# Local attention with two stage orders swapped, and a state space preamble written as one program

**Profiler page.** One profiled execution on the slowest core, in us unless ns is written; L12 is line 12 of the kernel. 1 busy time (PEld: TensorE's weight loads), 2 busy tenths in 40 slices (PEclk: granted clock), 3 DMA queues, 4 the chain that ended last, 5 costly groups with the idle time before them and its releaser, 6 DMA issues. The chain is left out here.

```text
span 2977.7 us, 46092 instructions
## 1 busy us (share of the span) xinstructions
PE 2379.4 (80%) x14122; PEld 1162.6 (39%) x14170; DVE 1978.6 (66%) x3016; ACT 1327.7 (45%) x2837; POOL 1018.4 (34%) x790
## 2 busy tenths in 40 slices
PE   6499999995699999665577777847888787888877
PEld 3144444432443333221123323225555543555543
DVE  6777777763444444558898988956777535777733
ACT  3266666664322222214454554525555423555522
POOL 3311111110100000204565666636666324666611
PEclk9799999998699999887799999978999898999999
DMA  4300000000000000000000000010111000111101
GB/s 144 82 20 26 22 22 23 26 18 1 11 0 0 0 0 0 0 0 0 0 1 1 0 0 0 0 60 22 27 26 26 19 0 11 26 26 25 26 6 28
DMA packets 45027, 54.15 MB, mean 18 GB/s; under 512 B 8400, under 2 KB 36048, under 8 KB 44496
## 3 DMA queue, kind: packets, MB, share of 16 engines
q1 hardware_dynamic: 44880, 52.26, 6.5%
HBM read 25.63 MB, written 9.44 MB: 12 GB/s over the span
## 5 line engine op out<-in xcount | busy, mean ns | idle before, releaser
L786 DVE TENSOR_REDUCE at_pm<-ps 128x1 f32<-128x512 f32 (+3 forms) x768 | 391.9, 553 | 126.1 <-PE ps L617 79.8
L753 ACT ACTIVATE at_p<-ps 128x512 f32<-128x512 f32 (+3 forms) x768 | 350.5, 488 | 193.0 <-PE ps L639 146.2
L1483 POOL TENSOR_TENSOR sc_seen<-hT 128x1024 f32<-128x1024 f32 x128 | 300.9, 2351 | 184.3 <-DVE hT L1539 158.9
L1539 DVE TENSOR_TENSOR_SCAN hT<-sc_decay,ps 128x1024 f32<-128x1024 f32 x128 | 292.7, 2287 | 19.3 <-ACT sc_decay L1447 12.5
L1384 PE MATMUL ps<-sc_seen,ident 128*128 128x512 f32 x512 | 265.3, 643 | 36.3 <-POOL sc_seen L1483 27.3
L617 PE MATMUL ps<-at_k,at_q 125*128 125x512 bf16 (+3 forms) x768 | 251.4, 330 | 42.5 <-DMA at_k<-qk_parts 33.8
L636 PE MATMUL ps<-at_q,at_k 128*128 128x512 bf16 (+3 forms) x720 | 234.6, 327 | 17.4 <-ACT at_p L753 6.9
L1103 ACT ACTIVATE mi_gate<-ps,w_odd 128x512 f32<-128x512 f32 (+1 forms) x136 | 93.6, 689 | 331.4 <-PE ps L1062 315.1
L1698 POOL TENSOR_TENSOR la_t<-la_t 128x1024 f32<-128x1024 f32 x64 | 150.4, 2350 | 243.3 <-DVE la_t L1946 243.3
L1452 ACT ACTIVATE hT<-ps 128x1024 f32<-128x1024 f32 x128 | 131.1, 1024 | 220.2 <-POOL sc_seen L1483 122.1
L1860 ACT ACTIVATE la_p<-ps,la_nm 128x128 f32<-128x128 f32 x512 | 182.5, 382 | 92.7 <-DVE la_nm L1918 92.7
(11 more groups left out here) (289 smaller groups left out, 4980.9 us busy)
## 6 DMA issues: line engine op xcount, KB each, us to landing
la_vs<-la_v SPq DMA_DIRECT2D x128, 128.0 KB, 2.3
qk_parts<-pj_piece SPq DMA_DIRECT2D x56, 128.0 KB, 2.4
w_odd<-in_w_l1f SPq DMA_DIRECT2D x1, 4361.0 KB, 13.2
at_k<-qk_parts SPq DMA_DIRECT2D x32, 128.0 KB
w_odd<-in_w_l0f SPq DMA_DIRECT2D x1, 3313.5 KB, 16.1
at_q<-qk_parts SPq DMA_DIRECT2D x32, 96.0 KB
resid<-in_x SPq DMA_DIRECT2D x4, 512.0 KB, 7.3
at_q<-qk_parts SPq DMA_DIRECT2D x32, 64.0 KB
```

The lines of the kernel that those rows point to most:

```text
L753: nc.scalar.activation(probs[pv_of(c, kt) % 3][:, h, lo:CH], ps[:, BANK_S2 + u % 2, 0:CH - lo], ACT.Exp, scale=HD0 ** -0.5).then_inc(p_rea ...
L786: nc.vector.tensor_reduce(part_max[side][:, c, h * TPC + qt % TPC, k0 // CH:k0 // CH + 1], ps[:, BANK_S1 + u % SCORES, 0:n], axis=AX.X, op ...
L1483: nc.gpsimd.tensor_tensor(seen[n % 2][:, :], state[n % 2], c_rows[n % 2], ALU.mult).then_inc(weighed, 1)
L1539: nc.vector.tensor_tensor_scan(state[n % 2], decay[n % 2][:, :], flat(BANK_PUSH), 0.0, ALU.mult, ALU.add).then_inc(scanned, 1)
```

**Starting point.**

| what | value |
|---|---|
| time, median of 3 runs | 2983.28 us (2979.46 to 2987.12) |
| profiled execution, time and span | 2979.54 us, span 2977.7 us |
| first product of `scan_inputs` to last addition of `steps` | 1260.34 to 1433.92 us of the span |
| `steps`: starts of one chunk's polynomial to the next, settled | 10.56 us, mean of two (1397.36 to 1418.48) |
| `steps`: ScalarE's first chunk to its second (Abs, Relu, Exp, Ln) | 4.45 us (1343.84, 1348.29) |
| local attention: maxima of one round to the next | 10.69 us (2597.19, 2607.88), 64 rounds |
| 1264 to 1300 us: TensorE busy, granted clock | 25.92 of 36 us, 0.90 |
| 1336 to 1430 us: TensorE busy, granted clock | 40.02 of 94 us, 0.66 |
| 2480 to 2825 us (second attention layer): TensorE, VectorE, GpSimd busy, clock | 284.21, 257.62, 218.48 of 345 us, 0.97 |

**Computes.**

```python
# state space layer, inputs of the scan
xz = einsum('bld,ed->ble', x, W_in); x_ssm, z = split(xz, 2)      # 2 x 256 features
B_mat, C_mat = x_ssm @ W_B, x_ssm @ W_C                            # 16 states each
dt = softplus(einsum('bld,ed->ble', x_ssm, W_dt) + b_dt)
y  = selective_scan(x_ssm, A, B_mat, C_mat, dt) + x_ssm * D; y = y * silu(z)
...
# local attention, 8 heads of 64, windows of 64 looking one window back
q, k, v = split(shift_token(x) @ wqkv, 3)
q, k = rotary_xpos(l2norm(q) * qs, l2norm(k) * ksc)
x = x + softmax(mask(q @ k.T * 8)) @ v @ wo
```

**Patch.**

`scan_inputs` and `steps` become one program, unrolled. TensorE makes x and z of chunk c+1 ahead of the B and C product of chunk c, which has two banks in turn; the step size products follow with no barrier. The cutting of B and C takes five VectorE operations a chunk in place of eight. Of the polynomial's five VectorE operations the first becomes a Square on ScalarE, and the intermediate results lie in PSUM instead of SBUF. In local attention one stage moves in GpSimd's order and one in VectorE's.

```diff
 def state_space(nc, dram, g):
         scan_inputs(nc, dram, g, t)
-        steps(nc, g, t)
         scan(nc, g, t)
...
+        fixing = lambda c: ps[:, BANK_F + 2 * (c % 2):BANK_F + 2 * (c % 2) + 2, :]
...
             def _(pe):
+                for c in range(NCH):
+                    enter(c)
+                    if c:
+                        b_and_c(c - 1)
+                b_and_c(NCH - 1)
+                for c in range(NCH):
+                    step_size(c)
...
             def _(act):
+                def logs(c):
+                    side = c % 2
+                    act.wait_ge(e_done, c + 1)
+                    if c < 2:
+                        act.wait_ge(cut, NCUT * NCH)
+                    nc.scalar.activation(fixing(c), e[side][:, :, :], ACT.Square, bias=third[:, 0:1]).then_inc(squared, 1)
+                    if c >= 2:
+                        act.wait_ge(added, 2 * (c - 1))
+                    nc.scalar.activation(log[side][:, :, :], e[side][:, :, :], ACT.Ln, bias=1.0).then_inc(log_done, 1)
+                for c in range(NCH):
+                    read(c)
+                    decay(c)
+                    logs(c)
...
             def _(dve):
+                def pieces(c):
+                    dve.wait_ge(bc_ready, c + 1)
+                    src, left = ps[0:96, BANK_BC + c % 2, :], rest[c % 2]
+                    n = NCUT * c
+                    nc.vector.tensor_copy(t["bc"][0:96, at(c)], src).then_inc(cut, 1)
+                    dve.wait_ge(cut, n + 1)
+                    nc.vector.tensor_tensor(left[:, :], src, t["bc"][0:96, at(c)], ALU.subtract).then_inc(cut, 1)
+                    dve.wait_ge(cut, n + 2)
+                    nc.vector.tensor_copy(t["bc"][0:64, at(c)], left[0:64, :]).then_inc(cut, 1)
+                    dve.wait_ge(cut, n + 3)
+                    nc.vector.tensor_tensor(left[0:32, :], left[0:32, :], t["bc"][0:32, at(c)], ALU.subtract).then_inc(cut, 1)
+                    dve.wait_ge(cut, n + 4)
+                    nc.vector.tensor_copy(t["bc"][0:32, at(c)], left[0:32, :]).then_inc(cut, 1)
...
+                    x, f = e[c % 2][:, :, :], fixing(c)
+                    n = NFIX * c
+                    dve.wait_ge(squared, c + 1)
+                    nc.vector.scalar_tensor_tensor(f, f, 14.0 / 9.0, x, ALU.add, ALU.mult).then_inc(fix_step, 1)
+                    dve.wait_ge(fix_step, n + 1)
+                    nc.vector.scalar_tensor_tensor(f, f, -4.0, x, ALU.add, ALU.mult).then_inc(fix_step, 1)
+                    dve.wait_ge(fix_step, n + 2)
                     dve.wait_ge(log_done, c + 1)
-                    ops = (lambda: nc.vector.scalar_tensor_tensor(f, x, -4.0 / 3.0, x, ALU.add, ALU.mult),
-                           lambda: nc.vector.scalar_tensor_tensor(f, f, 2.0, x, ALU.add, ALU.mult),
-                           lambda: nc.vector.scalar_tensor_tensor(f, f, -4.0, x, ALU.add, ALU.mult),
...
+                    nc.vector.scalar_tensor_tensor(f, f, -0.25, log[c % 2][:, :, :], ALU.mult, ALU.subtract).then_inc(fix_step, 1)
+                    dve.wait_ge(fix_step, n + 3)
+                    if c >= 2:
+                        dve.wait_ge(added, 2 * (c - 2) + 1)
+                    nc.vector.scalar_tensor_tensor(fix[c % 2][:, :, :], x, SMALL, f, ALU.is_lt, ALU.mult).then_inc(fix_step, 1)
+                for c in range(NCH):
+                    keep_x(c)
+                    if c:
+                        pieces(c - 1)
+                pieces(NCH - 1)
+                for c in range(NCH):
+                    correct(c)
...
 def local_attention(nc, g, layer, x, out, masks):
-                rounds(((4, shift), (3, join), (3, norm)))
+                rounds(((4, shift), (3, norm), (3, join)))
...
-                rounds(((0, maxima), (-1, keep_oT), (0, keep_even), (2, scale), (-1, add), (3, sum_squares),
+                rounds(((0, maxima), (-1, keep_oT), (0, keep_even), (-1, add), (2, scale), (3, sum_squares),
                         (3, rope_straight), (3, rope_turned), (0, finish)))
```

More of the change, by code:

```diff
@@ L1154, in scan_inputs @@
         sb = lambda name, shape, dt=FP: ctx.enter_context(nc.sbuf_tensor("si_" + name, shape, dt))
+        pair = lambda name: [sb(f"{name}{i}", [P, NH, CH]) for i in range(2)]
         sem = lambda name: take_semaphore(nc, g, "si_" + name)
-        hT, ps, w, mod = g["hT"], g["ps"], g["w_even"], g["mod"]
+        hT, ps, w, mod, dt = g["hT"], g["ps"], g["w_even"], g["mod"], t["dt"]
         tmp = sb("tmp", [P, 1])
-        p_all = sb("p", [96, CH], BF)
-        rest = sb("rest", [96, CH])
+        third = sb("third", [P, 1])
+        rest = [sb(f"rest{i}", [96, CH]) for i in range(2)]
+        size, e, log, fix = pair("size"), pair("e"), pair("log"), pair("fix")
         zero_set, sel_step, exp_done, vstep = sem("z"), sem("se"), sem("ex"), sem("vs")
         xz_ready, x_copied, z_copied, bc_ready, cut = sem("xz"), sem("xc"), sem("zc"), sem("br"), sem("cu")
+        v_ready, v_read, abs_done, e_done, squared, log_done, fix_step, added = (
+            sem(n) for n in ("v", "r", "a", "e", "q", "l", "f", "d"))
+        NCUT, NFIX = 5, 4
+        SMALL = 2.0 ** -6
+        BANK_X, BANK_Z, BANK_BC, BANK_V, BANK_F = 0, 2, 4, 0, 4
+        at = lambda c: slice(c * CH, (c + 1) * CH)
+        fixing = lambda c: ps[:, BANK_F + 2 * (c % 2):BANK_F + 2 * (c % 2) + 2, :]
         with nc.Block() as block:
@@ L1164, in _ @@
             def _(pool):
+                nc.gpsimd.memset(third[:, :], -2.0 / 3.0).then_inc(zero_set, 1)
                 nc.gpsimd.memset(t["select"][:, :, :], 0.0).then_inc(zero_set, 1)
-                pool.wait_ge(zero_set, 1)
+                pool.wait_ge(zero_set, 2)
                 for k in range(3):
@@ L1171, in _ @@
                                             pattern=[[-1, 32], [0, P]], channel_multiplier=1).then_inc(sel_step, 1)
+                pool.wait_ge(sel_step, 3)
+                for c in range(NCH):
+                    side = c % 2
+                    pool.wait_ge(fix_step, NFIX * (c + 1))
+                    nc.gpsimd.tensor_tensor(log[side][:, :, :], log[side][:, :, :], fix[side][:, :, :],
+                                            ALU.add).then_inc(added, 1)
+                    pool.wait_ge(added, 2 * c + 1)
+                    pool.wait_ge(v_read, c + 1)
+                    nc.gpsimd.tensor_tensor(dt[:, :, at(c)], dt[:, :, at(c)], log[side][:, :, :], ALU.add).then_inc(added, 1)
@@ L1173, in _, with enter @@
             @block.tensor
             def _(pe):
-                pe.wait_ge(g["l1a_loaded"], 16)
[L1176 to L1188, removed]
+                def enter(c):
+                    if c:
+                        pe.wait_ge(x_copied, c)
+                        pe.wait_ge(z_copied, c)
+                    for k in range(4):
+                        last = nc.tensor.matmul(ps[:, BANK_X + k, :], L1A(w, "W_in")[:, k * P:(k + 1) * P], hT[:, at(c)],
+                                                start=True, stop=True)
+                    last.then_inc(xz_ready, 1)
@@ new lines, in b_and_c, with step_size @@
+                def b_and_c(c):
+                    pe.wait_ge(x_copied, c + 1)
+                    if c >= 2:
+                        pe.wait_ge(cut, NCUT * (c - 2) + 2)
+                    for k in range(NH):
+                        last = nc.tensor.matmul(ps[0:96, BANK_BC + c % 2, :], L1A(w, "W_bc")[:, k * 96:(k + 1) * 96],
+                                                t["xs"][:, k, at(c)], start=(k == 0), stop=(k == NH - 1))
+                    last.then_inc(bc_ready, 1)
+                def step_size(c):
+                    if c >= 2:
+                        pe.wait_ge(v_read, c - 1)
+                    else:
+                        pe.wait_ge(x_copied, NCH)
+                        pe.wait_ge(z_copied, NCH)
+                    for half in range(NH):
+                        for k in range(NH):
+                            last = nc.tensor.matmul(ps[:, BANK_V + 2 * (c % 2) + half, :],
+                                                    L1A(w, "W_dt")[:, k * DI + half * P:k * DI + (half + 1) * P],
+                                                    t["xs"][:, k, at(c)], start=(k == 0), stop=(k == NH - 1))
+                    last.then_inc(v_ready, 1)
@@ L1195, in _, with read, decay @@
                 nc.scalar.preload_act_table_set("silu_and_others")
-                act.sem_inc(z_copied, 1)
-                with act.Fori(0, NCH) as c:
+                for c in range(NCH):
                     act.wait_ge(xz_ready, c + 1)
-                    nc.scalar.activation(t["sz"][:, :, bass.ds(c * CH, CH)], ps[:, 2:4, :], ACT.Silu).then_inc(z_copied, 1)
+                    nc.scalar.activation(t["sz"][:, :, at(c)], ps[:, BANK_Z:BANK_Z + 2, :], ACT.Silu).then_inc(z_copied, 1)
+                nc.scalar.preload_act_table_set("natural_log_exp_and_others")
+                act.wait_ge(zero_set, 2)
+                def read(c):
+                    side = c % 2
```

(78 more changed lines are left out.)

**Estimate beforehand.** It took TensorE's copy wait and VectorE beside GpSimd to bind the preamble, and TensorE's wait for the residual sum to bind local attention. Savings of 70 and 48 us gave 2865 us, range 2838 to 2900 in 8 of 10 cases.

**After the run.** Run time went down by 5.2%.

The changed kernel takes 2828.19 us (median of 4 runs, 2821.76 to 2828.91) against 2983.22 us before: a ratio of 0.9476, with a 95% interval of 0.946 to 0.9492. The profiled execution has a span of 2826.3 us, 151.4 less than before.

| stretch | before, us | after, us | difference |
|---|---|---|---|
| all up to the first product of the preamble | 1260.34 | 1255.48 | -4.9 |
| preamble, first product to last addition | 173.6 | 105.2 | -68.4 |
| scan, to the first local attention (hand-over in front included) | 561.8 | 564.9 | +3.1 |
| first layer of local attention and feed forward | 483.3 | 443.9 | -39.4 |
| second layer | 482.7 | 439.8 | -42.9 |

The account below looks back on a forecast made before the run.

Parts of the forecast that it names:

- The step that failed: Local attention: with the residual sum first, weighing and scores come sooner, maxima 0.7 us sooner; a round 9.9 instead of 10.69 us.
- the term: Local attention: 0.8 us saved in each of 64 rounds, 51 us in all, of which 48 were counted.
- The preamble: Stretch before the scan, inputs then steps: 103 us forecast instead of 173.6, 70 us less.
- the two reasons that were tested: Preamble: making x ahead removes TensorE's copy wait, up to 3.82 us a chunk; PSUM operands keep VectorE operations at 1.23 us.
- the 49 us forecast: Preamble's inputs, to the first step: 5.6 us for the first chunk, 7 x 5.5, about 5 for the last cut.
- the last cut: End of the preamble's inputs: the last chunk's cutting was expected to add about 5 us before the first step.
- The way to a slower kernel that was named: Preamble at half clock gains only about 20 us; later join delays scaling 0.6 us a round, 38 us: 3001 us; slower: 0.02.

**Why the prediction was right in direction and too small.**

**The main cause: a ring of waits through GpSimd, opened by writing the norm ahead of the join.** Before the change a round of local attention, 10.70 us, was taken up from end to end by one chain: on VectorE the scaling of q and k by their norms, the residual sum (0.2 us), the sum of squares and the two rotary products (ropes); then on GpSimd the addition that joins the ropes (join, 2.35 us) and the norm (0.24 and 2.93 us); then the next scaling. The norm needs nothing of the ropes or the join, so ahead of the join it runs while VectorE makes the ropes. It stays on the way to the scaling, but the 2.5 us from the ropes' start to the join no longer add to it: scaling, squares' sum, norm and join now take 8.1 us (2504.39 to 2512.47), and the next scaling, at 2513.92, does not wait for them. With the new preamble and the old orders the kernel took 2912.0 us; the norm's place alone brought it to 2840.11, the residual sum's place alone to 2892.95, both to 2828.19. Of the 155 us the two orders make about 84, and 72 of these come with the norm's place alone; the new preamble makes the other 72.

**The step that failed** is the one in local attention. The prediction saw both waits, 0.86 us of the scaling for the norm and 1.10 us of TensorE's weighing of the values for the sum behind it, and counted its saving from the second: with the residual sum first the weighing starts sooner, the scores follow, the maxima come 0.7 us sooner and a round falls to 9.9 us, 0.8 us less. On the rest of the way, from the maxima through the output map to the next residual sum, it counted no gain. The runs showed that the wait for the sum was an effect: with the norm first and the sum still behind the scaling, TensorE hardly waits for it and a round is 9.74 us, while with the sum first and the norm behind the join a round is still 10.50. And the way from the maxima to the end of the output map shrank too, from 4.25 us (2597.19 to 2601.44) to 3.87 (2500.28 to 2504.15): the transposition of the output, for which the output map waits, began 1.32 us behind the maxima instead of 1.71. A round became 9.53 us, so the term was 1.17 instead of 0.8 us a round.

**Rounds not counted.** The rounds that fill the pipeline ran at the ring's own pace, 10.49 us, and now take 8.51. From the start of a layer's attention to the normalization of its first tile this saves 6 us in one layer and 7 in the other, which a count of settled rounds leaves out; from there to the last tile's normalization 33 and 35 us are saved. That makes 81 of the 82 us that the traces show for the two layers, where the prediction counted 48.

**The preamble was right in size, and the two reasons that were tested held.** Forecast were 70 us, the run with the preamble alone gained 72. Inputs: 5.5 us a chunk forecast, 5.15 measured; with the B and C product put back right behind the x product a chunk took 6.71 and the inputs 11 us more. In all the inputs fell from 77.2 us (1260.34 to 1337.51) to 49.4, so 17 of these 28 us belong to the shorter cutting, the two banks and the unrolled program, which no run took apart. That the 49 us forecast were met is in part luck: TensorE waited 5.01 us for the first copy of x, which the forecast did not have, while the 5 us that it had for the last cut did not hold up the steps' products, and the settled chunks were shorter. Steps: 5.5 us a chunk forecast, 5.38 measured, and with the polynomial's results in SBUF 8.98. From ScalarE's first read to GpSimd's last addition the steps took 90.1 us before, 77.6 with the results in SBUF and 52.1 in the changed kernel; the first 12.5 us, with the Square on ScalarE and the unrolled loop among their causes, were not taken apart. The Trainium skill, "SBUF — State Buffer", section "Who interferes with whom", says that a VectorE instruction with at most one SBUF input, outside its two-port modes, does not contend with GpSimd, while one with two contends with a GpSimd instruction that reads SBUF; it calls the lock on their shared ports an exclusive one. The traces agree: 1.23 us beside GpSimd's additions with one input in PSUM, 3.25 with both in SBUF, and GpSimd's own additions up from 2.36 to 3.2 us.

**The way to a slower kernel that was named did not come.** It was that TensorE stays at half clock through the preamble while the later join holds up the scaling. The clock granted in the settled inputs (1272 to 1305 us) was 1.00, the upper of its two levels, with TensorE busy for all 33 us, against 0.88 in the inputs before (1266 to 1336 us, TensorE busy for 45.78 of 70); in the steps it was 0.86 (1305 to 1361 us) against 0.66. And the join, though it now comes after the norm, holds nothing up in a settled round: the scaling follows the sum without a wait.

**What to carry to other kernels.**

Where engines go through rounds in a written order, add up the start-to-start distances along the waits until the chain comes back to the operation it began with; in this kernel the ring that summed to the period was what bound, and the wait beside it was only its effect. The rounds that fill the pipeline showed that ring bare. On an engine in such a ring, try writing first what is ready first, whatever the order of the algorithm.

The occupied share of an engine alone does not show such a ring. The Trainium skill, "Perfetto Trace Analysis", section "Identifying the Most-Contended Engine", has one optimize first the engine with the highest occupancy, TensorE being judged in another way. The runs do not bear that out here: from 2490 to 2810 us of the trace of before VectorE was busy for 240.15 of 320 us and GpSimd for 206.95, and swapping two stages on GpSimd gained 72 us where the swap on VectorE gained 19. What pointed to GpSimd was VectorE's idle time, the 0.86 us for the norm in front of every scaling in a settled round.

**What the runs showed of the hardware that was not expected.**

GpSimd's second shift copy takes 0.29 us in the settled rounds of the changed kernel and took 1.17 to 1.18 before, where it fell beside the scaling, which has two inputs in SBUF. With the norm in front it no longer does; with GpSimd's old order put back it took 1.17 to 1.18 again, and so it does in the changed kernel's filling rounds, where it falls beside the scaling too (1939.62 and 1939.87). A power of 128x16 values costs GpSimd 2.93 us, more than its addition of 128x1024 values at 2.35. And at the start of the preamble, in both traces, a VectorE operation on 128x4 values takes 3.71 us while GpSimd fills the selection mask, and ends within 0.03 us of one of GpSimd's fills (1262.99 and 1262.96 in the changed kernel, where it holds the first copy of x back). That the fill is the cause was not tried apart.
